# Four-layer cross attention: key tiles in pairs, one exponential over two banks, the mask in a 128-row matmul

**Profile.** One profiled execution on the slowest core, in us unless ns is written; L12 is line 12 of the kernel. 1 busy time (PEld: TensorE's weight loads), 2 busy tenths in 40 slices (PEclk: granted clock), 3 DMA queues, 4 the chain that ended last, 5 costly groups with the idle time before them and its releaser, 6 DMA issues. The chain is left out here.

```text
span 2936.6 us, 53226 instructions
## 1 busy us (share of the span) xinstructions
PE 2668.3 (91%) x22817; PEld 1702.5 (58%) x22817; DVE 1313.6 (45%) x3437; ACT 879.9 (30%) x1462; POOL 229.6 (8%) x239
## 2 busy tenths in 40 slices
PE   3999989999899998999989999899998999999998
PEld 2556655566555665566655665556655566555665
DVE  4444453444534454244543436444363443634435
ACT  1233232332223322333223333233332332323323
POOL 3000020000200001000110001100020000200002
PEclk9999998999989998999989999999998999989999
DMA  2100000000100001000010000100001000010000
GB/s 88 35 22 2 30 4 34 22 2 30 37 1 22 2 30 37 1 22 1 30 37 1 22 1 30 37 22 1 30 1 37 22 2 30 1 37 22 2 30 2
DMA packets 19274, 59.93 MB, mean 20 GB/s; under 512 B 1538, under 2 KB 16127, under 8 KB 16640
## 3 DMA queue, kind: packets, MB, share of 16 engines
q1 hardware_dynamic: 19000, 56.08, 5.6%
HBM read 55.49 MB, written 0.46 MB: 19 GB/s over the span
## 5 line engine op out<-in xcount | busy, mean ns | idle before, releaser
L592 ACT ACTIVATE probs<-score,key_bias 128x448 f32<-128x448 f32 (+2 forms) x592 | 375.8, 635 | 560.7 <-PE score L1025 560.7
L1044 PE MATMUL accum<-probs,v 128*17 128x56 f32 (+2 forms) x12544 | 374.8, 228 | 5.9 <-ACT probs L592 4.8
L592 ACT ACTIVATE probs<-score 128x448 f32<-128x448 f32 (+1 forms) x384 | 208.9, 544 | 509.2 <-PE score L1020 509.2
L648 DVE TENSOR_REDUCE row_max<-proj 112x1 f32<-112x500 f32 x288 | 184.7, 674 | 355.5 <-PE proj L980 355.5
L1044 PEld LDWEIGHTS accum<-probs,v 128*17 128x17 f32 (+2 forms) x12544 | 182.1, 94 | 211.1 <-issue 199.3
L722 DVE COPY probs<-accum 128x224 f32<-128x224 f32 (+1 forms) x32 | 14.4, 450 | 586.1 <-PE accum L1044 586.1
L1025 PE MATMUL score<-q_hi,ones 4*128 4x448 f32 (+2 forms) x592 | 273.7, 462 | 0.0
L888 PE MATMUL score<-q_x,k_hi 128*128 128x448 f32 (+2 forms) x592 | 250.8, 424 | 0.0
L889 PE MATMUL score<-q_x,k_lo 128*128 128x448 f32 (+2 forms) x592 | 217.0, 367 | 0.0
L890 PE MATMUL score<-q_x,k_hi 128*128 128x448 f32 (+2 forms) x592 | 216.8, 366 | 0.0
L1025 PEld LDWEIGHTS score<-q_hi,ones 4*128 4x128 f32 (+2 forms) x592 | 104.8, 177 | 185.0 <-issue 185.0
(11 more groups left out here) (199 smaller groups left out, 4625.4 us busy)
## 6 DMA issues: line engine op xcount, KB each, us to landing
wmlp<-w_mlp_dram SPq DMA_DIRECT2D x16, 2048.0 KB, 8.9
raw<-ctx_dram SPq DMA_DIRECT2D x9, 1408.0 KB
rawmask<-mask_dram SPq DMA_DIRECT2D x9, 328.1 KB
wf<-w_f_dram SPq DMA_DIRECT2D x1, 2048.0 KB
wmlp<-w_kv_dram SPq DMA_DIRECT2D x1, 1664.0 KB
raw<-ctx_dram SPq DMA_DIRECT2D x9, 92.0 KB
rp<-rows_dram SPq DMA_DIRECT2D x1, 560.0 KB
q_hi<-mx_hi SPq DMA_DIRECT2D x33, 1.8 KB
```

The costliest lines, as they stand in the source:

```text
L592: nc.scalar.activation(probs[0:kt, j % NPR, :], score[0:kt, j % 4, 0:GW], ACT.Exp, bias=bias).then_inc(exp_done, 1)
L648: ins = nc.vector.tensor_reduce(row_max[:, p, h:h + 1], src, AX.X, ALU.max)
L1044: ins = mm(accum[32 * quad:32 * quad + hd + 1, c:c + w], vt[0:kn, t, h, :], probs[0:kn, j % NPR, i * w:(i + 1) * w], start=quad not in ope ...
```

**Timings so far.**

| | before |
|---|---|
| median of 3 runs | 2948.24 us (2947.38 to 2956.61) |
| span of the profiled execution | 2936.6 us |
| TensorE matmul (PE) busy | 2668.3 us, 91% |
| TensorE weight load (PEld) busy | 1702.5 us, 58% |
| VectorE (DVE) busy | 1313.6 us, 45% |
| ScalarE (ACT) busy | 879.9 us, 30% |
| GpSimd (POOL) busy | 229.6 us, 8% |
| mean granted TensorE clock | 0.949 |

**Reference program.**

```python
# every layer, for each head (32 heads of 8 in layer 0, 16 heads of 16 in layers 1 to 3)
scores = q @ k.T * scale                 # layer 0: + mask0;  layers 1, 3: -inf where mask_bool is False
                                         # layer 2: -inf where mask_int is 0, keys = context + x
attn = softmax(scores)                   # 56 x 1500 (layer 2: 56 x 1556)
out = attn @ v
out = out @ Wo                           # + bias, gate, norm, residual; layers 2 and 3 end in an MLP
```

**Patch.** Two key tiles form a step. Their scores fill two neighbouring banks, one ScalarE instruction takes the exponential of both, and then the values of the pair before are issued, one step late instead of two. The four score banks and the probabilities are thus two slots of two. A unit of the maximum covers two pairs of heads for one key range: `score` gives two slots of two banks, and from group 1 on `proj` is a single slot of two banks. The units of the next group go behind the first 3, 4, 5, 4 pair steps of layers 0 to 3. The maximum is no longer subtracted by a 4-row matmul of ones: a 128-row operand `om` holds ones and, in rows 0 and 32, the two masks, and `less_max` holds the maxima and ones in the row that picks the mask. The bias per key and the steps that made it are gone; GpSimd builds `om` once per batch. The last tile of 92 keys is now 128 wide, with the padding masked.

```diff
-    return ((0, 390), (390, 390), (780, 388), (1168, 388))
+    return ((0, 398), (398, 398), (796, 398), (1194, 398))
...
-    t = [(128 * i, 128) for i in range(NT - 1)] + [(128 * (NT - 1), LAST)]
-    return t + [(LK, LQ)] if layer == 2 else t
-BEFORE_MAX = (6, 3, 3, 3)
+    t = [(128 * i, 128) for i in range(NT)]
+    return t + [(LKP, LQ)] if layer == 2 else t
+def tile_pairs(layer):
+    t = list(enumerate(key_tiles(layer)))
+    return [t[i:i + 2] for i in range(0, len(t), 2)]
+SCORES_AHEAD = (3, 4, 5, 4)
...
-    return [("s", layer, p, h) for p in range(4 * group, 4 * group + 4) for h in range(len(units(layer)))]
+    return [("s", layer, w, h) for w in (2 * group, 2 * group + 1) for h in range(len(units(layer)))]
...
-        nt = len(key_tiles(layer))
-        span = nt - BEFORE_MAX[layer]
+        nt = len(tile_pairs(layer))
+        span = SCORES_AHEAD[layer]
         for t in range(nt):
             out.append(("t", layer, g, t))
             if t < span:
                 out += ahead[len(ahead) * t // span:len(ahead) * (t + 1) // span]
-            if ahead and t == span + (layer > 0):
+            if ahead and t == span:
...
-                return score[:, n % 4] if s[2] < 4 else proj[:, n % 2]
+                return score[:, 2 * (n % 2):2 * (n % 2) + 2] if s[2] < 2 else proj
...
+                            nc.gpsimd.tensor_scalar(om[:, :], mask_b[:, :], om_sel[:, 0:1], om_sel[:, 1:2],
+                                                    ALU.mult, ALU.add).then_inc(om_ready, 1)
...
-                            if j >= NPR:
-                                act.wait_ge(pv_done, j - NPR + 1)
-                            bias = 0.0 if l == 0 else key_bias[0:kt, int(l == 2), t:t + 1]
-                            nc.scalar.activation(probs[0:kt, j % NPR, :], score[0:kt, j % 4, 0:GW], ACT.Exp,
-                                                 bias=bias).then_inc(exp_done, 1)
+                            if j >= 2:
+                                act.wait_ge(pv_done, j - 1)
+                            src = score[0:kt, 2 * (j % 2):2 * (j % 2) + 2, 0:GW]
+                            dst = probs[0:kt, j % 2, :].rearrange("p (b c) -> p b c", b=2)
+                            n = len(pair)
+                            nc.scalar.activation(dst[:, 0:n, :], src[:, 0:n, :], ACT.Exp).then_inc(exp_done, 1)
...
-                            ins = nc.vector.tensor_tensor_reduce(src, src, m[0:PAIR, k:k + w], 1.0, -3.0e38,
-                                                                 ALU.add, ALU.max, row_max[:, p, h:h + 1])
+                            for i, p in enumerate(pairs_of(l, w)):
+                                ins = nc.vector.tensor_tensor_reduce(src[:, i], src[:, i], m[0:PAIR, k:k + kw], 1.0,
+                                                                     -3.0e38, ALU.add, ALU.max,
+                                                                     row_max[:, p, h:h + 1])
...
-                        if j - steps_before[l] >= 4:
-                            pe.wait_ge(exp_done, j - 3)
-                        o = score[0:kn, j % 4, 0:GW]
+                        if j - steps_before[l] >= 2:
+                            pe.wait_ge(exp_done, j - 1)
+                        for i, (_, (k, kn)) in enumerate(tile_pairs(l)[t]):
...
+                                o = score[0:kn, 2 * (j % 2) + i, 0:GW]
...
-                            ins = mm(o, ones4[:, 0:kn], diag_max[:, g * GW:(g + 1) * GW], start=False, stop=True)
+                                ins = mm(o, om[:, k:k + kn], less_max[g], start=False, stop=True)
...
-                            if n >= 2 and lagging[n - 2][0] == s[1]:
-                                values(*lagging[n - 2])
+                            if n >= 1 and lagging[n - 1][0] == s[1]:
+                                values(*lagging[n - 1])
...
-                            for m, (tile, p) in enumerate(((mask_row, 32), (mask_row, 0))):
-                                for t, (k, kn) in enumerate(key_tiles(0)):
-                                    ins = mm((score[:, 0], chain)[m][0:kn, t:t + 1], tile[p:p + 1, k:k + kn],
-                                             one_bf[p:p + 1, :], start=True, stop=True)
```

More of the change, by code:

```diff
@@ L117, in score_steps, with pairs_of @@
 def score_steps(layer, group):
-    return [("s", layer, p, h) for p in range(4 * group, 4 * group + 4) for h in range(len(units(layer)))]
+    return [("s", layer, w, h) for w in (2 * group, 2 * group + 1) for h in range(len(units(layer)))]
+def pairs_of(layer, duo):
+    if layer == 0:
+        return (2 * duo, 2 * duo + 1)
+    return (2 * duo, 2 * duo + 1)
 def attend_steps(layer):
@@ L176, in batch_order @@
     c = chain("3ot", "3norm", "3ont", "3o", "3yt", "3up", "3down")
-    return o + fill([c[0], ("bias",), c[1], ("xt0",), ("q0",)] + c[2:], next_batch(), C3)
+    return o + fill([c[0], ("om",), c[1], ("xt0",), ("q0",)] + c[2:], next_batch(), C3)
 def first_order():
     work = next_batch()
-    return [("mask",), ("stats",), ("bias",), ("xt0",), ("q0",)] + work
+    return [("mask",), ("stats",), ("om",), ("xt0",), ("q0",)] + work
 def next_batch():
@@ L223, in fused_attention_kernel @@
         a_lo = sb("a_lo", [128, KT, 512], F32R)
[L225 to L228, removed]
+        k0_hi = sb("k0_hi", [128, LKP], F32R)
+        k0_lo = sb("k0_lo", [128, LKP], F32R)
+        k_hi = sb("k_hi", [128, 2, LKP + LQ], F32R)
+        k_lo = sb("k_lo", [128, 2, LKP + LQ], F32R)
         v0 = sb("v0", [128, NT, 8, 9])
         v = sb("v", [128, NT + 1, 16, 17])
-        NPR = 4
-        probs = sb("probs", [128, NPR, GW])
+        probs = sb("probs", [128, 2, 2 * GW])
         q0_hi = sb("q0_hi", [128, 4 * GW], F32R)
         q_x = sb("q_x", [128, 4 * GW], F32R)
[L236 to L241, removed]
+        rawmask = sb("rawmask", [128, LKP])
+        mask_b = sb("mask_b", [128, LKP + LQ], BF16)
+        mask_i = sb("mask_i", [128, LKP + LQ], BF16)
+        om = sb("om", [128, LKP + LQ], F32R)
         wkv_hi = sb("wkv_hi", [128, KT, KVCOLS], F32R)
@@ L246, in fused_attention_kernel @@
         vp = sb("vp", [128, VPW])
-        rp = sb("rp", [LQ, 11 * D])
+        rp = sb("rp", [128, 11 * D])
+        mask_row = rp[64:97, 0:LK // 2].bitcast(BF16)
         gate = sb("gate", [LQ, 1])
-        tgate = sb("tgate", [LQ, 1])
+        tgate = gate
         bk1 = sb("bk1", [128, 2])
+        selects = sb("selects", [128, 10])
+        sel, sel2, om_sel = selects[:, 0:4], selects[:, 4:8], selects[:, 8:10]
         xcur = sb("xcur", [LQ, D])
@@ L267, in fused_attention_kernel @@
         mx0_hi, mx0_lo = sb("mx0_hi", [4, 4, PAIR], F32R), sb("mx0_lo", [4, 4, PAIR], F32R)
[L268 to L271, removed]
+        turned = sb("turned", [PAIR, 128])
+        less_max = (sb("less_max", [128, GW], F32R)[:, :], a_lo[:, 0, 0:GW])
+        one_row = rawmask[0:1, 0:LK]
         st = sb("st", [LQ, 16])
         rec = sb("rec", [LQ, 16])
-        half_pow = sb("half_pow", [128, NT])
+        by_tile = sb("by_tile", [128, 4, NT])
+        half_pow, cvar, crs, cshift = (by_tile[:, i] for i in range(4))
         cst = sb("cst", [128, NT, 6])
         cmv = sb("cmv", [128, NT, 2])
-        cvar = sb("cvar", [128, NT])
-        crs = sb("crs", [128, NT])
-        cshift = sb("cshift", [128, NT])
         def vec(name, n=None, p0=0, p1=128):
@@ L285, in row @@
         def row(name):
[L286 removed]
+            return rp[0:LQ, RP[name] * D:(RP[name] + 1) * D]
         ident = vec("ident")
@@ L337, in _ @@
             def _(pool):
-                fills = [(k0_hi[96:128, :].bitcast(F32), 0.0), (k0_lo[96:128, :].bitcast(F32), 0.0), (one_row, 1.0),
-                         (ones4[:, :].bitcast(F32), 1.0), (one_bf[:, :], 1.0), (half_pow[:, :], -0.5),
+                fills = [(k0_hi[:, :].bitcast(F32), 0.0), (k0_lo[:, :].bitcast(F32), 0.0), (one_row, 1.0),
+                         (k0_hi[64:64 + LQ, LK:LKP].bitcast(F32), NEG), (half_pow[:, :], -0.5),
+                         (k_hi[:, :, LK:LKP].bitcast(F32), 0.0), (k_lo[:, :, LK:LKP].bitcast(F32), 0.0),
+                         (rawmask[64:128, LK:LKP], 0.0), (turned[:, :], 0.0), (turned[:, 0:1], 1.0), (turned[:, 32:33], 1.0),
+                         (mask_b[:, LK:LKP + LQ], NEG), (mask_i[:, LK:LKP], NEG), (mask_i[:, LKP:LKP + LQ], 0.0),
                          (raw[:, NT - 1, :], 0.0),
-                         (v0[:, :, :, :], 1.0), (v[:, :, :, :], 1.0),
-                         (mask_i[:, LK:LK + LQ], 0.0), (key_bias[:, :, :], 0.0)]
+                         (v0[:, :, :, :], 1.0), (v[:, :, :, :], 1.0)]
                 for n, (tile, value) in enumerate(fills):
@@ L386, in _ @@
                 nc.vector.tensor_copy(row("bv1"), chain[0:LQ, 256:512]).then_inc(setup_fold, 1)
+                for to, first in ((sel, 0), (sel2, 32)):
+                    nc.vector.tensor_tensor(to, ident[:, 1:5], ident[:, first:first + 1].broadcast_to([128, 4]),
+                                            ALU.add)
```

(129 more changed lines are left out.)

68 lines of the change are left out of this document (29 added, 39 removed).

**Outcome.** Change in run time: +13.7%.

The changed kernel takes 3356.93 us (median of 4 runs, 3336.34 to 3364.42) against 2948.47 us before: the ratio is 1.137, 95% interval 1.133 to 1.141. It is 408 us slower. Its profiled execution took 3364.42 us, with a span of 3362.8 us.

What follows compares the result with a forecast made beforehand. The prediction took TensorE to bound the attention loops, so time could only come from its issue order. Gains of 251 us against costs of 230 us made 21 us less than 2948 us: 2927 us, range 2850 to 3005 us.

Steps and rivals of the forecast that it cites:

- The step that failed: Layer 0 attention loops: back-to-back maximum units wait for one another, 1.5 us per stall, 9 times per batch, 108 us.
- The price of a pair in layers 1 to 3: Attention loops of layers 1 to 3: a pair falls from 3.05 us to 2.4 us, saving about 198 us.
- The waits there: Layers 1 to 3: two masked passes and their read-outs make about 1.9 us, 7 times per batch, 106 us.
- The row count: Layers 1 to 3: the 128-row operand removes two shape changes per tile, each 0.1 us plus 0.1 us weight load.
- Layer 0's own gain: Layer 0 keeps its 64-row matmul and gains about 0.2 us on each of 192 pairs, 38 us.
- The 15 us for the bias step: The bias step goes, with its waits, saving roughly 15 us, an estimate.
- the later last exponential of each layer: End of each layer: the last exponential comes later, costing about 0.5 us, 32 times, 16 us.
- The other side: Values still restart at each head block; a pair saves only 0.45 us, 61 us of gain missing, kernel takes 2988 us.

**Why the prediction was wrong.**

The forecast was 2927 us, between 2850 and 3005 us; measured were 3356.93 us, 13.7% more than before.

**The main cause is the granted clock of TensorE in layer 0, which waits between back-to-back maximum units kept down.** In the changed kernel such a unit takes both `proj` banks, so the second of two has to wait until VectorE has read the first: 1.29 us idle, 9 times in each attention loop of layer 0. The clock in these loops was 0.50 (1.2 GHz), against 0.86 to 0.96 before, and a loop took 142 to 145 us instead of 80 to 87. Four runs show that it is so. With useless matmuls in the waits, and everything else kept, the kernel took 2912.7 us, at a clock of 0.95 to 1.00 in layer 0. With the units of layer 0 back in single banks and spread so that none waits, it took 2910.1 us. The old kernel with two double units back to back, and nothing else of the change, took 3361.4 us (325 us more than before at the least); with the same units one at a time it took 2977.9 us.

**The step that failed** is the one that priced each wait at its own length: 1.5 us times 72 in layer 0, 108 us, with all other durations left at full clock. The idle itself was close, 93 us. But the loop as a whole ran at half clock, and that cost some 426 us: the windows of the eight loops add up to 1151 us, and to 725 us with the waits filled. The trace of the kernel before did show the danger. Seven of its eight layer 0 loops began at 0.50, as their first 6 to 8 us show, here that of the second batch element:

```profile
442.00:450.00 8.00, 7.97 (x17) 4.74 (x17) 2.72 (x4) 1.09 (x2) 0.00 (x0) 0.50 0.67 251
```

The mean clock of these loops was 0.86 to 0.96, not 1.00 as in layers 1 to 3. So the waits fell into loops that first had to get the clock back, where layers 1 to 3 of the changed kernel, with 9.7 us of waits in 100 us, started at 1.00 and kept it. That this is why they kept it is not shown: with the subtraction over 5 rows one of these loops stood at 1.00 for its first 6 us and then fell to 0.50. In the old kernel with two double units back to back a clock that had come back to 1.00 fell again at a single wait of 1.29 us and stayed at 0.50 for the last 58 us of the loop.

The Trainium skill, "TensorE: Matmul & The Clock Gate", section "What's actually happening", says that the throttled state is the default and activity releases it. The traces agree in part: the same loop with added matmuls stood at 0.95 to 1.00, but with the units in single banks one loop was busy for 42 of 42 us and still at 0.50. The same page of the Trainium skill, in its section "A second HAM failure mode: psum-queue depth-cycling", tells of a kernel whose clock went up and down because of short idle times between groups as it cycled through PSUM banks. The old kernel with the double units did that; the changed kernel did not, its clock stayed at 0.50 to the end of each loop, and that cost 53 us in a loop of 144.

**The price of a pair in layers 1 to 3 was right.** 2.4 us were estimated, 2.35 us measured, against 3.05 us for two single tiles. The waits there were set at about 1.9 us and came to 1.3 to 1.5 us (2.9 us idle in a loop with two of them, 3.8 us with three). The loops of these layers got 112 us faster net, where the forecast had 92 us. The forecast counted 304 pairs, of which 16 steps of layer 2 hold a single tile and have no second one to share with.

**The row count was underrated in what it does.** The forecast saw that a matmul of few rows costs a gap at each change of shape. It is so: 5 rows in place of 128 added 0.49 us to a pair at full clock. The Trainium skill, "TensorEngine Tiling (Array Packing)", section "Key Properties", says that changing the tiling mode drains the engine. The gaps of 0.29 to 0.40 us against 0.20 us fit that, if few rows count as another mode, which no trace here shows. What was not seen is that few rows, or their gaps, weigh on the clock as soon as there are waits too. With 5 rows and the same waits five of the six loops of layers 1 to 3 that were read fell to between 0.56 and 0.74, and the kernel, with the waits of layer 0 filled, took 3504.7 us instead of 2912.7 us. So the 128 rows are what kept the clock of the changed kernel in layers 1 to 3. Layer 0 keeps a 64-row matmul. Whether that is why its clock did not hold was not tried; with the waits gone five of its eight loops still stood at 0.72 to 0.75 with next to no idle time.

**Layer 0's own gain was about half of what was estimated:** a pair takes 2.51 us at full clock (with the waits filled, from the values of one pair to those of the next) where two single tiles took 2.62 us before (1.31 us from one first score matmul to the next), 0.11 us less where 0.2 us were forecast, 21 us in place of 38 us.

**The 15 us for the bias step do not show.** Outside the loops the span has 1357 us before (2936.6 - 668 - 912), 1380 us with the waits filled, and 1412 us in the changed kernel. The forecast had 1 us more there, 16 us for the later last exponential of each layer less these 15 us; measured are 23 us more. At one loop end of layer 1 the way from the last score matmul to the next projection grew from 1.48 to 1.89 us, 0.41 us where 0.5 us were forecast, which would make 13 us of the 23. What the rest is stays open.

**The other side** that the forecast named, that the values might cost a restart at each head block (2988 us), did not come. The true other side, the clock, was not among what it weighed. Without it the forecast comes close, 2927 us against 2912.7 us with the waits filled, but in part by luck. That kernel held a higher clock in layer 0 than the one before, and terms missed both ways: the loops of layer 0 cost 57 us where 70 us were forecast, those of layers 1 to 3 gave 112 us instead of 92 us, and the rest cost 23 us instead of 1 us.

**What to carry to other kernels.**

Price a wait on TensorE twice: by its length, and by what the loop around it costs at half clock. A loop that already enters at 0.50 in the row of granted clocks, as layer 0 did here, is a warning. When producers are merged into bigger units, count the slots again: a unit that fills every bank of its ring turns two in a row into a wait, and moving one of them behind other work can be worth much more than the wait (383 us for 93 us of idle time here). To see whether the clock is at stake, fill the wait with matmuls into a free bank: if the kernel gets faster with more work, it is.

**What the runs showed of the hardware that was not expected.**

- A loop of 144 us ran at 0.50 throughout although TensorE was busy for 132 us of it, and in its last group, which has no units and no waits, the clock did not come back in the 16 us shown here or in the 4 us that followed:

```profile
622.00:638.00 16.00, 16.00 (x87) 7.75 (x87) 0.00 (x0) 3.67 (x4) 0.00 (x0) 0.50 0.00 0
```

- With the units in single banks TensorE was busy for 42 us on end at 0.50 before the clock rose, while one wait of 1.29 us was enough in another kernel for it to fall.
- Adding 288 matmuls made the kernel 444 us faster.
- Few rows can cost more through the clock than through their gaps: with the same idle time per loop, 5 rows in place of 128 in one of four score matmuls took the mean clock of five of six loops of layers 1 to 3 from 1.00 to between 0.56 and 0.74.
